# Query biases as row products, spread norms, phi loaded turned, and reordered stores in a one-core perceiver block

**Profile.** How to read it: one execution, slowest core, us unless ns; L and a number is a source line. 1 busy time by engine, 2 the same in 40 slices (tenths; PEclk the granted TensorE clock), 3 DMA queues, 4 the chain that set the end, 5 groups by cost and what they waited for, 6 DMA issues and landing times. The chain is left out here.

```text
span 598.6 us, 9730 instructions
## 1 busy us (share of the span) xinstructions
PE 564.1 (94%) x3484; PEld 449.9 (75%) x3484; DVE 346.4 (58%) x702; ACT 362.3 (61%) x1004; POOL 333.3 (56%) x256
## 2 busy tenths in 40 slices
PE   5899999999999999998898689989999999999998
PEld 5787899899989999887666467445555787677787
DVE  3534434446444634743777588697998998525100
ACT  1433865665764876872797587338999894654300
POOL 1654798648666674754469475133354789916000
PEclk9988999999999999999899799999999999999999
DMA  7350454463442433176057600400000644968100
GB/s 259 136 212 35 155 198 152 153 207 142 152 168 104 154 128 97 60 226 184 2 159 209 197 1 1 141 2 0 1 1 1 119 93 152 293 205 267 36 12 25
DMA packets 44293, 72.36 MB, mean 121 GB/s; under 512 B 4435, under 2 KB 35027, under 8 KB 43478
## 3 DMA queue, kind: packets, MB, share of 16 engines
q1 hardware_dynamic: 44246, 71.74, 37.7%
HBM read 64.38 MB, written 7.35 MB: 120 GB/s over the span
## 5 line engine op out<-in xcount | busy, mean ns | idle before, releaser
L384 POOL TENSOR_TENSOR ctxT_lo<-front,ctxT_hi 128x1024 fp32r<-128x1024 f32 x32 | 76.7, 2399 | 62.7 <-ACT ctxT_hi L675 62.7
L389 POOL TENSOR_TENSOR ctx_lo<-ctx_in,ctx_hi 128x1024 fp32r<-128x1024 f32 x32 | 76.7, 2400 | 16.4 <-ACT ctx_hi L680 16.4
L504 PE MATMUL ps<-ctx_hi,pT_hi 128*128 128x256 f32 x256 | 75.4, 295 | 1.8 <-DVE pT_lo L835 1.8
L506 PE MATMUL ps<-ctx_hi,pT_lo 128*128 128x256 f32 x256 | 72.4, 283 | 0.0
L505 PE MATMUL ps<-ctx_lo,pT_hi 128*128 128x256 f32 x256 | 72.3, 283 | 0.0
L1677 POOL TENSOR_TENSOR disp<-disp,dinv 128x512 f32<-128x512 f32 x32 | 33.6, 1051 | 52.2 <-DVE dinv L1960 52.0
L827 DVE TENSOR_SCALAR_CACHE_REDUCE scores<-ps,qbk 128x512 f32<-128x512 f32 x32 | 24.0, 751 | 63.6 <-PE ps L474 61.3
L1740 PE MATMUL ps<-front,turned 128*128 128x512 f32 x128 | 60.2, 591 | 0.0
L699 ACT CAST pT_hi<-ps 128x512 fp32r<-128x512 f32 x64 | 34.1, 591 | 42.0 <-PE ps L486 42.0
L1788 PE MATMUL ps<-front,comb 128*128 128x256 f32 x256 | 57.8, 381 | 0.0
L1788 PEld LDWEIGHTS ps<-front,comb 128*128 128x128 f32 x256 | 47.6, 190 | 7.6 <-issue 1.6
(11 more groups left out here) (234 smaller groups left out, 1366.1 us busy)
## 6 DMA issues: line engine op xcount, KB each, us to landing
front<-in_ctx_turned_dram SPq DMA_DIRECT2D x32, 512.0 KB, 4.2
ctx_in<-in_ctx_dram SPq DMA_DIRECT2D x32, 512.0 KB, 3.3
back<-in_L_ffn_expert_w_dram SPq DMA_DIRECT2D x11, 1024.0 KB, 5.4
turned<-in_L_ffn_expert_w_dram SPq DMA_DIRECT2D x5, 1024.0 KB, 7.2
disp<-qk_parts_dram SPq DMA_DIRECT2D x4, 768.0 KB, 5.7
disp<-in_L_ffn_phi_w_dram SPq DMA_DIRECT2D x1, 2048.0 KB, 11.0
front<-in_L_ffn_expert_b_dram SPq DMA_DIRECT2D x4, 512.0 KB, 10.8
qk_parts_dram<-scores SPq DMA_DIRECT2D x4, 384.0 KB, 5.1
```

Source lines behind the costliest of these rows:

```text
L384: nc.gpsimd.tensor_tensor(ctxT_lo[:, n % RING, :, :], turned_in[:, n % SLOTS, :, :], ctxT_hi[:, n % RING, :, :].bitcast(F32), ALU.subtract ...
L389: nc.gpsimd.tensor_tensor(ctx_lo[:, m % RING, :], ctx_in_sb[:, m % SLOTS, :], ctx_hi[:, m % RING, :].bitcast(F32), ALU.subtract).then_inc( ...
L504: nc.tensor.matmul(pO[q][:, 0:D], pT_hi[:, c % 2, q, cols], hi, start=c == 0 and j == 0, stop=False)
L506: last = nc.tensor.matmul(pO[q][:, 0:D], pT_lo[:, c % 2, q, cols], hi, start=False, stop=c == NCH - 1 and j == J - 1)
```

**Starting point.**

| | before |
|---|---|
| median of 3 runs | 599.92 us (598.08 to 603.24) |
| profiled execution | 600.41 us |
| its span | 598.6 us |
| mean granted TensorE clock | 0.985 of full speed |
| TensorE (PE) busy | 564.1 us, 94% |
| ScalarE (ACT) busy | 362.3 us, 61% |
| VectorE (DVE) busy | 346.4 us, 58% |
| GpSimd (POOL) busy | 333.3 us, 56% |
| DMA moved | 72.36 MB, mean 121 GB/s |

**Task.**

```python
# 1 cross attention on the norm of x
q = norm(x) @ Wq.T + bq
k = ctx @ Wk.T + bk
v = ctx @ Wv.T + bv
att = softmax(q @ k.T / 16) @ v
x = x + (norm(x) + att) @ Wo.T + bo
# 2 causal self attention, 16 heads of 16, three of them with a focus factor of 1.6 on a third of the keys
x = x + self_attention(norm(x)) 
# 3 soft mixture of experts
h = norm(x)
logits = h @ phi_w.T + phi_b            # 2048 slots
D, C = softmax over an expert's slots, softmax over experts
x = x + C @ (tanh(norm(D.T @ h)) @ expert_w + expert_b)
```

**Change tried.** It has five parts.

- The product `Wq' bk` is made as a row, the same on all partitions, in a PSUM bank (`bk_row`). VectorE multiplies the norms by it and sums along the row. The narrow matmuls that formed `qbk` go, and the four that made the column `Wq' bk`.
- `transpose_h(0)` moves ahead of the bias products. The statistics and norms of batches 1 to 3 move from ahead of batch 0's chunks to between them, and their transposes from chunks 0 to 2 to chunks 4 to 6.
- `x`, the two weights and the three biases are laid out for the load on the host, and Wq with Wk, and the biases, are one load each.
- `phi_w` is handed over turned. 32 transposes and 8 copies go; the load waits until self attention's first two batches have been scored.
- The store of stage s + 1 is issued ahead of the load of stage s, for s from 2 on. The load of stage 2 and the store of stage 3 move behind the end of the cross attention block.

```diff
@@ sync, cross attention
-            for s in range(3):
                 store_parts(sp, kept, qk_dram, parts(s), s)
                 if s == 0:
                     sp.wait_ge(ctxTlo_g, NCH * B)
-                stack_rows(sp, kept, qk_dram, q_rows, k_rows, s)
-            store_parts(sp, kept, qk_dram, parts(3), 3)
+                if s < 2:
+                    stack_rows(sp, kept, qk_dram, q_rows, k_rows, s)
             sp.wait_ge(phi_in, 32)
@@ sync, self attention
+            stack_rows(sp, kept, qk_dram, *first_rows(kept), 2)
+            store_parts(sp, kept, qk_dram, parts_in(kept.first, 3), 3)
             stack_rows(sp, kept, qk_dram, *first_rows(kept), 3)
+            store_parts(sp, kept, qk_dram, parts[:, 0, :, :], 4)
             for s in range(4, 8):
-                store_parts(sp, kept, qk_dram, parts[:, s - 4, :, :], s)
+                if s < 7:
+                    store_parts(sp, kept, qk_dram, parts[:, s - 3, :, :], s + 1)
                 stack_rows(sp, kept, qk_dram, q_late, k_late, s)
-            sp.dma_start(phi_nat, phi_w.rearrange("(k p) d -> p k d", p=P)).then_inc(phi_in, 16)
+            sp.wait_ge(s_mm, 3 * 2 * NG)
+            sp.dma_start(kept.front[:], phi_turned).then_inc(phi_in, 16)
@@ gpsimd
+            first_scale(0, slice(0, QT))
             for n in range(NCH + 2):
                 turned_low(n)
+                if n == 3:
+                    first_scale(1, slice(QT, TT))
@@ tensor, ahead of the scores
+            transpose_h(0, pS[0])
+            pe.wait_ge(bqk_in, 16)
+            for a in range(DH):
+                for c in range(DH):
+                    nc.tensor.matmul(pO[1][:, a:a + 1], w_nat["k"][:, c, a * P:(a + 1) * P], bias["q"][:, c:c + 1],
+                                     start=c == 0, stop=c == DH - 1)
...
+            for c in range(DH):
+                last = nc.tensor.matmul(bk_row, bk_wide[:, c, :], w_nat["q"][:, c, :], start=c == 0, stop=c == DH - 1)
             last.then_inc(weights_mm, 1)
-            transpose_h(0, pS[0])
...
-            query_biases(0, QT, pO[1])
             pe.wait_ge(qklo_v, DH)
-            pe.wait_ge(qbk_v, 1)
             for c in range(NCH):
                 score(0, c)
-                if c < 3:
-                    pe.wait_ge(h1T_a, c + 1)
-                    transpose_h(c + 1, pO[0])
+                if 4 <= c < 7:
+                    pe.wait_ge(h1T_a, c - 3)
+                    transpose_h(c - 3, pO[0])
...
-                if c == 3:
-                    pe.wait_ge(h1T_a, B)
-                    query_biases(QT, TT, pO[0])
-            pe.wait_ge(qbk_v, 2)
+            pe.wait_ge(h1T_a, B)
@@ vector
+            def query_bias(b):
+                tiles = slice(QT * b, QT * (b + 1))
+                at_least(dve, qsum_v, b)
+                nc.vector.tensor_tensor(by_row, h_nat[:, tiles, :], bk_row.unsqueeze(1).broadcast_to([P, QT, D]), ALU.mult).then_inc(qprod_v, 1)
+                dve.wait_ge(qprod_v, b + 1)
+                nc.vector.reduce_sum(qbk[:, tiles], by_row, axis=AX.X).then_inc(qsum_v, 1)
+
+            def add_constant(first, end):
+                dve.wait_ge(qsum_v, end // QT)
+                nc.vector.tensor_scalar(qbk[:, first:end], qbk[:, first:end], small[:, DH:DH + 1], None, ALU.add).then_inc(qbk_v, 1)
...
             widen(bq_wide, "q")
+            widen(bk_wide, "k")
             dve.wait_ge(rstd_g, 1)
             first_norm(0, QT)
-            dve.wait_ge(x_in[1], 16)
-            first_statistics(QT, TT)
...
-            query_bias(0, 0, QT, pO[1])
-            dve.wait_ge(rstd_g, 2)
-            first_norm(QT, TT)
+            dve.wait_ge(h_v, QT)
+            query_bias(0)
+            add_constant(0, QT)
             for c in range(NCH):
                 dve.wait_ge(qbk_v, 1)
                 scores_out(0, c)
...
+                if c == 0:
+                    dve.wait_ge(x_in[1], 16)
+                if c < 2:
+                    first_sums(QT + 3 * c, QT + 3 * c + 3)
+                if c == 1:
+                    first_statistics(QT, TT)
                 if c == 3:
-                    query_bias(1, QT, TT, pO[0])
+                    dve.wait_ge(rstd_g, 2)
+                if 3 <= c < 6:
+                    first_norm(QT * (c - 2), QT * (c - 1))
+                if c >= 4:
+                    dve.wait_ge(h_v, QT * (min(c, 6) - 2))
+                    if c < 7:
+                        query_bias(c - 3)
+            add_constant(QT, TT)
             maxima(0)
@@ tensor, self attention (the transpose_phi calls of the same form behind i == 9 to 12 go too, with their copies)
-                if i == 8:
-                    pe.wait_ge(phi_in, 16)
-                    pe.wait_ge(out_v, 1)
-                    transpose_phi(0)
```

More of the change, by code:

```diff
@@ L59 @@
     back: object
+    first: object
     phib: object
@@ L77, with carried_tensors @@
     h2: object
-def carried_tensors(nc, st, bank, front, back, phib, wide, turned):
+def carried_tensors(nc, st, bank, front, back, first, phib, wide, turned):
     def right(name, shape, dt=F32):
@@ L89, in place @@
         return flat[:, first:first + a * b].rearrange("p (a b) -> p a b", a=a)
-    return Carried(bank=bank, wide=wide, sem={n: st.enter_context(nc.semaphore(n)) for n in SIGNALS}, front=front, back=back, phib=phib,
+    return Carried(bank=bank, wide=wide, sem={n: st.enter_context(nc.semaphore(n)) for n in SIGNALS}, front=front, back=back, first=first, phib=phib,
                    w_qkv=right("w_qkv", [P, DH, 3 * D]), w_proj=right("w_proj", [P, DH, D]), b_qk=right("b_qk2", [P, 2 * DH]),
@@ L111, in first_rows, with parts_in @@
     return tuple(a[:].bitcast(BF16).rearrange("p (h t) -> p h t", h=NH) for a in (kept.front, kept.back))
+def parts_in(flat, s):
+    first = (0, 1, 0, 1)[s] * NPART * HALF // 2 + s // 2 * 5 * HALF
+    return flat[:, first:first + NPART * HALF // 2].bitcast(BF16).rearrange("p (c t) -> p c t", c=NPART)
 def store_parts(sp, kept, qk_dram, parts, s):
@@ L197, in load_input_weights, with cross_attention @@
     sp.dma_start(to.w_qkv[:, :, 2 * D:], weights[:, :, 2 * D:]).then_inc(w_in, 16)
-def cross_attention(nc, x_sb, x_stats, x_mv, ident, kept, x, ctx, ctx_turned, Wq, bq, Wk, bk, Wv, bv, Wo, bo,
+def cross_attention(nc, x_sb, x_stats, x_mv, ident, kept, x_rows, ctx, ctx_turned, w_qk_rows, b_rows, Wv, Wo, bo,
                     c_attn_w, c_attn_b, c_proj_w, c_proj_b, phi_b, qk_dram, phi_dram):
@@ L218, in cross_attention @@
         w_by_head = sb("w_by_head", [P, DH, 2 * D])[:]
-        scores = (sb("scores", [P, NCTX])[:], kept.back[:])
+        scores = (kept.first[:], kept.back[:])
         ctxT_hi = sb("ctxT_hi", [P, RING, DH, CH], F32R)
@@ L226, in cross_attention @@
         qk_lo = sb("qk_lo", [P, DH, S], F32R)
-        bias = {w: sb(f"b_{w}", [P, DH]) for w in "qkv"}
+        bias_all = sb("b_qkv", [P, 3, DH])
+        bias = {w: bias_all[:, k, :] for k, w in enumerate("qkv")}
         early = kept.phib[:].bitcast(F32)
@@ L236, in cross_attention @@
         rstd = sb("rstd", [P, TT])
-        small = sb("small", [P, 2 * DH + 1])
+        small = sb("small", [P, DH + 1])
         qbk = sb("qbk", [P, TT])
@@ L248, in cross_attention @@
                  for k, w in enumerate("qkvo")}
+        w_qk_nat = scores[1][:, NCTX // 2:NCTX // 2 + 2 * DH * D].rearrange("p (k a d) -> p k a d", k=2, a=DH)
         h_nat = kept.wide[:].rearrange("p (t d) -> p t d", t=TT)
         bq_wide = kept.h2[:, 0, :].rearrange("p (a d) -> p a d", a=DH)
+        bk_wide = kept.h2[:, 2, :].rearrange("p (a d) -> p a d", a=DH)
         bv_wide = kept.h2[:, 1, :].rearrange("p (a d) -> p a d", a=DH)
+        by_row = kept.att
         h1T, h2T, w2, woT, att, attT, h2, rinv, power = (kept.h1T, kept.h2T, kept.w2, kept.woT, kept.att, kept.attT,
@@ L255, in cross_attention @@
         pT, pS, pE, pO = bank[0:2], bank[2:4], bank[4:6], bank[6:8]
+        bk_row = pE[0][:, 0:D]
         def probs_banks(c):
@@ L288, in parts @@
         def parts(s):
-            first = (0, 1, 0, 1)[s] * NPART * HALF // 2 + s // 2 * 5 * HALF
-            return scores[0][:, first:first + NPART * HALF // 2].bitcast(BF16).rearrange("p (c t) -> p c t", c=NPART)
+            return parts_in(scores[0], s)
         def rest(s):
@@ L320, in weight @@
                 sp.dma_start(w_nat[w], a.rearrange("(j p) d -> p j d", p=P)).then_inc(done, 16)
[L322 to L329, removed]
+            sp.dma_start(x_sb[:, 0:QT, :], x_rows[:, 0:QT, :]).then_inc(x_in[0], 16)
+            sp.dma_start(w_qk_nat, w_qk_rows).then_inc(wqk_in, 16)
+            sp.dma_start(bias_all[:], b_rows).then_inc(bqk_in, 16)
             load_turned(0)
-            sp.dma_start(x_sb[:, QT:, :], x[1:B].rearrange("b (q p) d -> p (b q) d", p=P)).then_inc(x_in[1], 16)
+            sp.dma_start(x_sb[:, QT:, :], x_rows[:, QT:, :]).then_inc(x_in[1], 16)
             load_turned(1)
@@ L377, in _, with first_scale @@
             pool.wait_ge(ident_ok, 2)
```

(103 more changed lines are left out.)

25 lines of the change are left out of this document (4 added, 21 removed).

**Effect.** New time over old: 0.9677, so faster.

The changed kernel takes 579.36 us in the median of 4 runs (578.66 to 586.08), against 599.69 us for the kernel before. The ratio is 0.9677, with a 95% interval of 0.963 to 0.9724: 20.3 us faster. The profiled execution took 578.67 us, with a span of 576.9 us.

The account below looks back on a forecast made before the run. The prediction took TensorE (94% busy) to bound the kernel nearly everywhere. Gains of 3.1 + 3.2 + 1.0 + 2 + 3.3 + 3 + 4 = 19.6 us, less 1.5 us and about 2 us, gave 16 us off: 584 us, range 577 to 592 us.

Parts of the forecast that it names:

- The narrow products in batch 0: Batch 0: removing the 24 narrow products saves their 3.11 us and 3.2 us lost at clock 0.50 behind them.
- VectorE's added work: Between the chunks: VectorE's norms and row products cost 1.5 us of waits, counted against the gain.
- Eight narrow products ahead of the first score: Ahead of the first scores: removing eight more narrow products saves 1.0 us, at the same price as batch 0's.
- The block's end: End of cross attention: TensorE waits 2.75 us; moving a store behind the end saves 2 us.
- The last stacked rows: Self attention: the last load, issued ahead, lands about 3.3 us earlier, and 3 us of the slow stretch go too.
- phi turned on the host: Self attention: removing eight groups of phi transposes saves 4 us, after what other waits give back.
- waits that reappear: Self attention: about 2 us taken off the summed gain for waits that come back.

**Why the prediction was right in the time, and where its terms were off.**

The forecast was 584 us, within 577 to 592 us; measured were 579.4 us. TensorE was the bound, and the gain is TensorE's time: work, waits, and the half speed that it ran at near them. The main cause is that half speed. By an estimate from the profiles about 11.6 of the 21.7 us of span gained are stretches that TensorE ran at half speed before and at full speed in the profiled execution now: 4.1 us ahead of the first score, 1.9 us in batch 0's first chunk, 2.6 us behind the narrow products of the query biases and 3 us (half of 6 us) behind the wait for the last stacked rows in self attention. What removed the last two is shown by putting it back. With 24 one-column products back in batch 0, its stage took 4.2 us more, 1.6 us of it at half speed. With only the order of stores and loads back, the wait was 5.69 us, the slow stretch stood behind it, and TensorE took 6.35 us more from the first score on late rows (those of batches 2 and 3) to the logits (5.5 us net of what came sooner ahead of that score). What brought the first two is open. With the new biases, norms and host layout alone batch 0 took 30.84 us in place of 38.59 us, and that kernel was 7.5 us faster than the one before (ratio 0.9882, 0.9823 to 0.994).

- **The narrow products in batch 0, 3.1 us and 3.2 us for the clock behind them.** The mechanism was right. With 24 products of one column put back at the same place, TensorE spent 2.6 us on them, and the scores behind ran at half speed for 4 us; with 128 columns the 2.6 us came without the slow stretch, by one profile of each. The stage gained 7.7 us in all, as read from the two timelines: about 3.0 us for the products, 2.6 us for the slow scores behind them, 1.9 us because chunk 0 of the kernel before ran at half speed too, and 0.5 us of a shorter wait for VectorE, less 0.3 us for transposes that wait for it now. The 1.9 us stand in no term of the forecast.
- **VectorE's added work, 1.5 us against.** Too much: the norms and row products between the chunks cost TensorE 0.3 us, though the row products alone take VectorE 1.4 us for a batch. The kernel before did all norms of batches 1 to 3 in one 6 us stretch ahead of its first score's eviction; spread out, they fit.
- **Eight narrow products ahead of the first score, 1.0 us.** This was the mis-sized term: the profiles show 4.8 us. The step that failed was to price the front by its own narrow products and not by the clock at which everything there runs. The kernel before had its queries at 3.75 us, the changed one at 1.97 us. But this is luck in part: with the same front the first score came at 16.15 to 16.41 us in four profiles and at 20.44 and 20.45 us in two. The sure part is 0.7 us. In one of these two the queries started at 15.61 us, against 15.52 us in the kernel before, so the gain stands behind them: the eight products had run while TensorE would have waited for the queries' low parts (`qk_lo`), a wait that is 1.08 us without them. The host layout made nothing earlier here: the first matmul, which waits for the weights, started at 6.54 us and not at 6.03 us. That the transposes ahead of the bias products make the early rise likelier was not settled. The two profiles without that move came to full speed only at about 25 us, but three other runs of the kernel with the transposes moved back were 3.7 to 5.7 us faster than its profiled one.
- **The block's end, 2 us.** It gave 2.25 us, as forecast: the wait fell from 2.75 us to 0.57 us.
- **The last stacked rows, 3.3 us, and 3 us for the clock behind.** The slow stretch was sized right, the wait was not, and that the sum fits is luck. The wait went from 5.34 us to nothing, more than 3.3 us, since the last load was issued by 308.5 us and not at 315.3 us as with the old order in the same kernel. In return other waits grew: those for ScalarE's exponentials are 5.8 us in all, and 4.0 us with the order put back. From the first score on late rows to the logits it was 6.35 us more with the order put back. The price that the forecast left out stands ahead of it: TensorE now waits 1.30 us for the first late rows, and 0.34 us with the old order.
- **phi turned on the host, 4 us, and 2 us for waits that reappear.** The transposes and the load of phi_w were worth 2.8 us, by the kernel that had only them put back. The forecast took 2 us off for waits that reappear, 2 us net; 2.8 us were there net. The waits did reappear: those for the exponentials are 5.8 us in all without the transposes and 3.1 us with them.

The waits that grew are in TensorE's waits of the changed kernel (line, what ended the wait, total us, times, longest):

```profile
PE ps L1192 <- ACT eA L1337: 3.4, 6, 1.9
PE ps L1200 <- ACT eB L1343: 2.4, 6, 0.5
```

In the kernel before the same two lines were:

```profile
PE ps L1173 <- ACT eA L1343: 1.9, 1, 1.9
...
PE ps L1181 <- ACT eB L1349: 0.6, 2, 0.4
```

That the forecast stood 4.6 us above the time comes from the front and batch 0, where 12.5 us were gained in the profiles and 5.8 us forecast. Self attention, its start and its end brought 10.6 us against 10.3 us forecast; 1.4 us were lost to a wait in the mixture of experts that no run explains. How much of the 4.1 us of the early clock is in the median of 579.36 us is argued, not shown: three of its four runs lie within 1.4 us of the profiled one that has the early rise, and the fourth is at 586.08 us.

**What to carry to other kernels.**

A matmul of one column costs TensorE as much as one of 128 columns here (24 took 2.6 us either way), and both times that 24 of them stood in batch 0 half speed followed, so that the wide matmuls behind them paid again; a matrix-vector product that an idle VectorE can do as a multiply and a sum belongs there. Where a store must land before its load is issued, issue the next store first: this order saved 6.35 us, because it took away a wait and the slow clock behind it, and gave 0.9 us back where the earlier rows came later. When work is taken from the bound engine in a stage with a long chain behind it, expect part of it back as waits.

**What the runs showed that was not expected.**

- The granted clock of a stretch does not show the slow start. From 10 to 20 us it reads 1.00 in a profile with the late rise and in one with the early rise alike, though the same eight matmuls take 3.75 us in the first and 1.97 us in the second. Durations of one known shape are the surer sign at the head of a kernel. With the late rise, in the kernel with phi turned on the chip:

```profile
10.00:20.00 10.00, 9.02 (x29) 6.89 (x27) 0.74 (x3) 3.19 (x6) 2.34 (x1) 1.00 0.61 219
```

And with the early rise, in the kernel with the order put back:

```profile
10.00:20.00 10.00, 8.29 (x46) 6.46 (x43) 4.81 (x10) 5.09 (x8) 5.64 (x3) 1.00 0.60 219
```

- Short waits bring the clock down in some profiles and not in others. The wait of 2.00 us ahead of the first expert inputs is in every profile, but the stage around it takes 126.5 to 127.0 us in five of them and 128.2 us in three, and only in these three does the granted clock fall in it, as here from 380 to 400 us in the kernel with the one-column products put back:

```profile
380.00:400.00 20.00, 18.78 (x55) 10.63 (x56) 13.60 (x27) 12.41 (x43) 6.30 (x6) 0.91 0.00 1
```

- A wait of over 5 us between matmuls was followed by half speed all three times that it was seen: 5.34 us in the kernel before, 5.69 us with the order put back, and 5.57 us with the new biases, norms and host layout alone, where half speed lasted for 3.6 us only and not for some 6 us:

```profile
329.68 0.58 PE L1189 MATMUL ps<-more 96*128 96x128 bf16 x4 [5.57 <-DMA more<-qk_parts_dram]
```

The Trainium skill (TensorE: Matmul & The Clock Gate, HAM oscillation — how this bites in real kernels) tells of kernels that wait for a DMA between bursts of matmuls and start slow behind each wait; the waits of 5.34, 5.57 and 5.69 us agree with it.
